# Gathers of a graph layer released four at a time by TensorE's count of tiles

**Profile.** The page is one execution under the profiler, slowest core; times in us unless marked ns, Lnnn a source line. Parts: engine busy times, 40 slices in busy tenths (PEclk is TensorE's granted clock), DMA queues, the critical chain, the costliest instruction groups (busy, mean ns, idle before and its releaser), DMA issues.

```text
span 2598.7 us, 74924 instructions
## 1 busy us (share of the span) xinstructions
PE 2456.9 (95%) x28844; PEld 1955.0 (75%) x28845; DVE 1617.1 (62%) x4276; ACT 1212.4 (47%) x1951; POOL 1923.4 (74%) x1885
## 2 busy tenths in 40 slices
PE   2999999999999999999999999999999999999996
PEld 1777776777777777777777777777777777777775
DVE  6666666666666666656666566666566666665665
ACT  1544445444445544445544445544345554444453
POOL 7777777777777767777777777777777777777772
PEclk9999999999999999999999999999999999999997
DMA  7333333333333333333333333333333333333322
GB/s 138 70 72 71 71 61 71 69 70 70 71 64 69 61 76 70 63 72 69 60 70 71 72 62 70 73 67 70 68 64 70 69 63 78 71 61 72 68 59 57
DMA packets 491784, 181.43 MB, mean 70 GB/s; under 512 B 449029, under 2 KB 461508, under 8 KB 491206
## 3 DMA queue, kind: packets, MB, share of 16 engines
q0 software_dynamic: 59392, 60.94, 12.8%
q1 hardware_dynamic: 259490, 68.52, 12.4%
q10 hardware_dynamic: 172510, 46.74, 8.3%
HBM read 172.85 MB, written 3.20 MB: 68 GB/s over the span
## 4 chain that ended last, share of the span: by engine, by line
PE 93%; ACT 2%; DVE 2%; issue 1%; DMA 1%; SPq 0%; DVEq 0%; POOL 0%; POOLq 0%; ACTq 0%
PE count_ps L1235 46%; PE x_sums_ps L1260 30%; PE unit_ps L1166 5%; PE turn_ps L1177 4%; PE attr_ps L1227 4%; ACT counts L1048 2%; PE x_sums_ps L1268 1%; PE turn_ps L1215 1%; PE turn_ps L1212 1%; DMA counts<-dst 1%; PE x_sums_ps L1269 1%; DVE sums L888 0%; PE attr_ps L1150 0%; PE count_ps L1289 0%; DVE x_tab L811 0%
## 5 line engine op out<-in xcount | busy, mean ns | idle before, releaser
L490 POOL DMA_INDIRECT rows<-x,src_cols x1856 | 1913.7, 1031 | 627.5 <-issue 556.4
L1235 PE MATMUL count_ps<-hot_key,hot_lo 128*128 128x343 bf16 x7614 | 1277.5, 312 | 0.0
L1048 ACT ACTIVATE counts<-count_ps 128x686 f32<-128x686 f32 x1269 | 1018.8, 803 | 384.2 <-PE count_ps L1235 364.7
L1235 PEld LDWEIGHTS count_ps<-hot_key,hot_lo 128*128 128x128 bf16 x7614 | 695.5, 101 | 397.2 <-issue 120.1
L1260 PE MATMUL x_sums_ps<-counts,x_tab 128*64 128x126 f32 (+1 forms) x13916 | 788.5, 272 | 48.7 <-ACT counts L1048 47.7
L746 DVE TENSOR_SCALAR hot_key<-count,cols 128x686 bf16<-128x686 f16 x1269 | 539.6, 425 | 453.3 <-PE count_ps L1235 421.8
L1260 PEld LDWEIGHTS x_sums_ps<-counts,x_tab 128*64 128x64 f32 x13916 | 755.0, 137 | 64.5 <-ACT counts L1048 60.0
L747 DVE SCALAR_TENSOR_TENSOR hot_lo<-count,cols 128x384 bf16<-128x384 f16 x1269 | 771.8, 608 | 0.0
L1227 PEld LDWEIGHTS attr_ps<-hot_rel,g_attr 128*128 128x128 f32 x1270 | 210.5, 192 | 38.4 <-issue 16.1
L1227 PE MATMUL attr_ps<-hot_rel,g_attr 128*128 128x14 f32 x1270 | 194.3, 227 | 6.9 <-issue 5.0
L1066 ACT ACTIVATE x_sums<-x_sums_ps 128x126 f32<-128x126 f32 (+1 forms) x71 | 19.6, 275 | 366.3 <-PE x_sums_ps L1260 366.3
(11 more groups left out here) (136 smaller groups left out, 956.8 us busy)
## 6 DMA issues: line engine op xcount, KB each, us to landing
rows<-edge_attr SPq DMA_DIRECT2D x116, 512.0 KB
g_attr<-edge_attr ACTq DMA_DIRECT2D x70, 576.0 KB
rows<-x,src_cols POOLq DMA_INDIRECT x1856
out<-x_tab SPq DMA_DIRECT2D x10, 256.0 KB
g_idx<-src ACTq DMA_DIRECT2D x70, 9.0 KB
g_idx<-dst ACTq DMA_DIRECT2D x70, 9.0 KB
g_w<-edge_weight ACTq DMA_DIRECT2D x70, 9.0 KB
stage<-src SPq DMA_DIRECT2D x29, 32.0 KB
```

The source lines that it names most:

```text
L490: pool.indirect_dma_start(out=rows[:, s, t, 0:F], out_offset=None, in_=x, in_offset=bass.IndirectOffsetOnAxis(ap=src_cols[:, c, k:k + 1].b ...
L1048: act.activation(counts[:, :, t * SPAN:(t + 1) * SPAN].rearrange("p (a h) d -> p a h d", a=2), count_ps[t % 2][:, :, 0:HALF].rearrange("p ...
L1235: last = pe.matmul(count_ps[b][:, a, 0:HALF], hot_lo[h][:, i, :], hot_key[h][:, a * HALF:(a + 1) * HALF], start=(i == 0), stop=(i == 2))
```

**Timings so far.**

| | before |
|---|---|
| median of three runs | 2602.93 us |
| profiled execution | 2600.43 us, span 2598.7 us |
| TensorE matmul busy | 2456.9 us (95%) |
| VectorE busy | 1617.1 us (62%) |
| ScalarE busy | 1212.4 us (47%) |
| GpSimd busy | 1923.4 us (74%) |

**Task.**

```python
h = x @ node_w.T
rf = edge_attr_64 @ review_w.T
m = (h[src] + rf) * edge_weight1
out = layernorm(x + segment_sum(m, dst, num_segments=12500), axis=-1)
```

**Change tried.** Before, GpSimd issued a unit's 16 gathers as soon as the slot was free. Now each unit has four quarters of four gathers, and ahead of each quarter GpSimd also waits on `counted`, the number of tiles TensorE has counted. The 64 quarters of a round are laid evenly over its ten groups of tiles, eight quarters (two units) ahead; the value waited for is always a tile of a group, so no release falls in the x sums. Quarters whose place lies before group 1 or behind the last group have no such wait. `gathers_begun`, which nothing waits for, is raised once for each quarter.

```diff
+QUARTERS = 4
+LEAD = 8
...
-        Unit = namedtuple("Unit", "u i b")
+        Unit = namedtuple("Unit", "u i b r")
...
-            return Unit(r * CYCLE + i, i % CYCLE, r * BATCH + i // BATCH)
+            return Unit(r * CYCLE + i, i % CYCLE, r * BATCH + i // BATCH, r)
...
+            def wait_progress(unit, quarter):
+                steps_ahead, at = divmod(((unit.i * QUARTERS + quarter - LEAD) * ROUND_GROUPS) / (CYCLE * QUARTERS), 1)
+                g = unit.r * ROUND_GROUPS + int(steps_ahead) + 1
+                if isinstance(g, int) and (g < 1 or g >= GROUPS):
+                    return
+                pool.wait_ge(counted, tiles_before(g) + int(at * GT) + 1)
+
             def gather_unit(unit):
...
-                pool.sem_inc(gathers_begun, 1)
                 for t in range(UT):
+                    if t % (UT // QUARTERS) == 0:
+                        wait_progress(unit, t // (UT // QUARTERS))
+                        pool.sem_inc(gathers_begun, 1)
                     k = unit.i % BATCH * UT + t
                     pool.indirect_dma_start(
```

**Outcome.** The edit hardly moved the run time (+0.33%).

The changed kernel took 2610.31 us (median of 10 runs, 2608.14 to 2612.45) against 2602.44 us for the kernel before on the same chip (10 runs, 2598.03 to 2603.11). The ratio is 1.0033, 95% interval 1.0023 to 1.0043: slower by a third of a per cent, 7.9 us by the medians (a ratio is estimated with its interval and need not equal the quotient of the two medians, here 1.0030). The profiled execution took 2610.14 us, its span is 2608.1 us.

A forecast was written before the change was run, and what follows sets the result against it. The prediction took TensorE to bound the kernel, with GpSimd nearly as full, and only the end to move: 2603 plus 5 us for the late last sum plus 1 us for the clock made 2609 us, range 2602 to 2621.

The forecast's parts named there:

- TensorE sets the time in the middle, so nothing can be won there: Steady steps: TensorE has 93% of the chain and waits only 47.7 us, for ScalarE; the change takes nothing off it.
- the gatherer keeps pace in the steps and stays about one unit ahead: Steady steps: 25.6 gathers of 1.33 us take 34.1 us of a 35.2 us step, so GpSimd stays about one unit ahead.
- the last 32 gathers end near 2579 and the last unit's sum starts near 2581, 5 us late: Program's end: the last two units' gathers stand behind the last step's six fours, the first released near 2506; 5 us added.
- GpSimd's early scaling of output rows is pushed into the critical tail: Program's end: the scaling stands behind the last gather in GpSimd's program and moves to 2579 and on; no separate size.
- the pause costs TensorE some of its clock, about 1 us (called a guess): TensorE: the pause may cost some of its clock, about 1 us more, a guess.
- at the head gathers stop, worth under 1 us to VectorE: Start-up: gathers stop from about 52 to 79 us, worth under 1 us to VectorE.
- A better end: Rival: last gathers back to back at 1.25 us, fewer gathers beside the start-up win back the rest; 2604 us, no chance given.
- That each of 464 waits costs GpSimd 0.2 us: Rival: waits outside a gather's shadow cost 93 us against 66.2 of slack, TensorE starves; about 2630 us, no chance given.

**Why the prediction was right.**

Forecast were 2609 us and a slower kernel, because the last two units' gathers would end late; measured were 2610.31 us and a ratio of 1.0033 (1.0023 to 1.0043).

**The main cause.** Pacing took the lead of the gatherer (GpSimd, which issues the gathers), and at the end of the program nothing hides that. The last unit's gathers began at 2526.18 us before the change and at 2563.39 with it, 37.2 us later. Before, they were landed some 28 us ahead of use: GpSimd was done with the last one at 2546.17, its landing is put at 2 us, as in the changed kernel, and TensorE's sum of that unit started at 2576.13. The lead lost is larger than that spare time. So TensorE now waits 8.22 us for them; counted from the start of the last step the sum starts 6.7 us later (80.28 us for 73.60), and everything behind it moves. Two runs show that this is the loss: with half of the last unit's 16 gathers left out and every other wait in place, the kernel took 2601.92 us against 2601.36 before (ratio 1.0000, 0.9991 to 1.0009); and with the pacing in the last round and for the last units alone it took 2608.05 us (1.0030, 1.0021 to 1.0039), with a wait of 6.97 us at the same place and the sum 80.24 us behind the last step's start.

**Forecast: TensorE sets the time in the middle, so nothing can be won there.** Right. TensorE's matmuls were busy 2458.2 us against 2456.9, and its wait for ScalarE ahead of the x sums was 47.7 us in both. That no gather is released in the x sums brought nothing: gathers released before them run through them all the same (in the last step from 2528 to 2539 us), since a step has 34.1 us of gathers in 35.2.

**Forecast: the gatherer keeps pace in the steps and stays about one unit ahead.** Right. The traces have no wait of TensorE for gathers ahead of the last unit. From the end of GpSimd's work on a unit to TensorE's sum of it there were some 56 us on average in the steady rounds before the change and 17 after it, where a unit's share of a step is 22 us; the smallest was 6.4 us, so with 2 us for landing the pacing left some 4 us to spare. With all the pacing in place but half of the last unit's gathers gone, no loss was left within 0.09%. One thing stays open: the 69 steps took 2429.3 us in the changed kernel's profiled execution and 2425.0 to 2427.4 in the six others, with and without pacing; a cost of 1 or 2 us in the steps is neither shown nor excluded.

**Forecast: the last 32 gathers end near 2579 and the last unit's sum starts near 2581, 5 us late.** The mechanism was right and the size 4 us short in the trace's time, since the sum started at 2585.10; counted from the last step's start it was 1.7 us short. This term assumed that the gatherer has caught up when the last step begins and that its first four there start at 2506 with TensorE's second tile. They started at 2511.08: TensorE itself came to the last step 2.3 us later than in the trace before, and for the other 2.8 us the gatherer was still busy with the four ahead of them. It had gone without a pause of over 1 us since 2370 us. The two durations were good: 24 gathers took 31.1 us (31.9 assumed), the last 32 took 40.9 to the last one's end (40.3 by the 1.26 us assumed for one). So was the landing, 1.97 us behind GpSimd's work on the last gather for an estimate of 2, and 1.93 us in the kernel paced in the last round alone. The Trainium skill, in DMA: Bandwidth & Descriptors, section Anatomy of one DMA — SWDGE (gpsimd) path, gives a fixed cost of about 2 us for such a DMA, most of it the receipt of the write. The two landings measured here agree if counted from the end of GpSimd's work on the gather; from its start they are 2.9 us.

**Forecast: GpSimd's early scaling of output rows is pushed into the critical tail.** It was pushed there, from 2563.15 to 2583.15, but cost nothing that the trace shows: all but its last 0.8 us fell into the 9.12 us for which VectorE itself waited for TensorE. That is luck of the place. With the groups of four released ten groups ahead and not eight, and in the run with half of the last unit's gathers left out, it came 10 us earlier and met VectorE's preparation of the last unit: an instruction of 0.27 us took 3.85 and 3.77 us, and TensorE waited 3.05 and 3.20 us for what follows it.

**Forecast: the pause costs TensorE some of its clock, about 1 us (called a guess).** The cost is there, and smaller in the end. Behind the 8.22 us pause the last unit's 32 matmuls took 1.94 us at a granted clock of 0.50, the lower of the two levels (1.2 GHz), for 1.08 us at 1.00 (2.4 GHz) in the trace before. From this sum to the last output products it was 8.4 us for 6.6. The stretch behind that was shorter, 14.6 us for 15.9: its 12 matmuls took 1.68 us for 2.90, and the clock granted over the stretch was 0.55 for 0.50. Together 23.0 us for 22.6, so 0.4 us.

**The sum.** Forecast were 6 us on top of 2603, 5 for the late sum and 1 for the clock; counted from the last step's start, the traces have 6.7 and 0.4, together 7.1, and the medians differ by 7.9. That the total came within 1.3 us of 2610.31 owes something to luck: the first term was too small and the second too large.

**Forecast: at the head gathers stop, worth under 1 us to VectorE.** GpSimd did stand still, from 49.8 to 79.1 us. TensorE's first unit came 0.6 us earlier, 75.56 for 76.16; in the other runs it came between 76.26 and 78.81 with or without the pause, so this is no gain that can be told from the noise.

**The rivals.** A better end was held possible, 2604 us, if the last gathers came back to back and the start-up won back the rest. They nearly did, 1.28 us each for the last 32, but began too late for that to help, and nothing shows at the head. That each of 464 waits costs GpSimd 0.2 us, so that TensorE starves at about 2630 us, fell: with the waits in place (444 of them, 448 in the changed kernel) but none binding (each group of four gathers released 20 such groups, five units, ahead and not eight) the kernel took 2601.07 us (0.9999, 0.9990 to 1.0008), and its last gather stood 42.7 us behind the start of the last step, as in the kernel before.

**What to carry to other kernels.**

An engine off the critical path that is taken up for 97% of the time (34.1 of 35.2 us here, issue included) wins back a lost microsecond only over some 30 others: here the lead took some 1,190 us to return once the pacing was taken out, and two waits of 38 us together, in the last round, were enough to lose it for good. Before holding back such a producer, look at the end of the program, where the consumer speeds up (TensorE's last four sums stood 3 to 6 us apart here, those in the steps 22 on average), and count how long ahead of use its last output lands; that spare time (28 us here), not the idle time of the steady part, is what may be spent. And see what stands behind the delayed work in the same engine's program: it moves as well, and by where it lands beside another engine it cost nothing or a wait of 3 us here.

**What the runs showed of the hardware.**

GpSimd's scaling (both inputs in SBUF) held up VectorE: a VectorE `TENSOR_TENSOR` of 128x112 elements, also with both inputs in SBUF, took 3.77 and 3.85 us beside it in two kernels, and 0.27 us in the changed kernel where no scaling ran:

```profile
2573.66 0.27 DVE L629 TENSOR_TENSOR unit_hot<-column,rel_cols 128x112 f32<-128x112 f32 x1
```

VectorE's copy from PSUM just ahead of it took its usual 0.69 us, though the first scaling had begun beside it. The Trainium skill, in SBUF — State Buffer, section Who interferes with whom, says that a VectorE instruction with two SBUF inputs contends with a GpSimd instruction that reads SBUF, and that the one that comes second waits out the other. The traces agree: GpSimd came first, at 2572.60 against 2573.08 us, and at 2572.93 against 2573.34. They add what happens with several GpSimd instructions in a row. The five scalings started 1.0 us apart, each recorded for about as long, and in both traces the VectorE instruction ended 0.2 us behind the end of the fourth, so it was not let in between the first four. The next VectorE instruction of the same kind took 0.68 us for its usual 0.27 and ended 0.14 us behind the fifth.
